# Four dense products of a graph network in one program, and degrees summed beside the attention

## What was changed

The three programs `Mix`, `Value` and `GcnProject` become one, `mix_chain`, of 100 steps: 25 tiles of k, then 25 of r, 25 of value, 25 of graph. SBUF holds two sets of weights; the chunks of the next product are loaded and split on every second step of the present one, through two raw buffers. The k pass prepares both mixed inputs of a tile: VectorE that of k, GpSimd that of r, which is stored to DRAM (`xr`) and loaded in the r pass. The transposed tile has one PSUM buffer where it had two. The graph product folds the factor dinv into its input and takes one VectorE operation for bias and scale. In the attention VectorE adds each block of `counts` to a 16-bit `total` on the first visit that loads it (25 of the 50 visits), and the degree matmuls follow at unit 77; `Value` no longer loads counts. The diff, cut to its core:

```diff
+NEW_VISITS = [v for v in range(NV) if VISITS[v][1] not in [b for _, b in VISITS[:v]]]
+SUM_UNIT = 2 * NEW_VISITS[-1] + 3
...
                     reach(sp, weighted, 4 * (v - 2))
+                    reach(sp, total_made, sum(1 for n in NEW_VISITS if n <= v - 3))
...
+                def add_total(v):
+                    n = NEW_VISITS.index(v)
+                    if n == 0:
+                        nc.vector.tensor_copy(total[:, :], cnt[:, v % 3, :]).then_inc(total_made, 1)
+                        return
+                    dve.wait_ge(total_made, n)
+                    nc.vector.tensor_tensor(total[:, :], total[:, :], cnt[:, v % 3, :], ALU.add).then_inc(total_made, 1)
+
+                def degree_steps(u):
+                    if u == SUM_UNIT - 1:
+                        dve.wait_ge(total_made, NB)
+                        nc.vector.tensor_copy(total_f[:, :], total[:, :]).then_inc(total_cast, 1)
+                    if u == SUM_UNIT + 2:
+                        dve.wait_ge(degrees_summed, 1)
+                        nc.vector.tensor_copy(degree[:, :], degrees[:, :, 0]).then_inc(degree_made, 1)
+                        dve.wait_ge(degree_made, 1)
+                        nc.vector.tensor_scalar(over[:, :], degree[:, :], PART_MAX, None, ALU.is_gt).then_inc(over_made, 1)
+                    if u == SUM_UNIT + 5:
+                        dve.wait_ge(over_summed, 1)
+                        nc.vector.reduce_max(largest[:, :], over_sums[0:1, :], AXX).then_inc(largest_made, 1)
+                        dve.wait_ge(largest_made, 1)
+                        nc.vector.tensor_copy(many[:, :], largest[:, :]).then_inc(many_made, 1)
...
                         weigh(u + 1)
+                    if u % 2 == 0 and u // 2 in NEW_VISITS:
+                        add_total(u // 2)
+                    degree_steps(u)
...
+                pool.wait_ge(degree_made, 1)
+                nc.gpsimd.tensor_tensor(dinv[:, :], degree[:, :], half[:, :], ALU.pow).then_inc(dinv_made, 1)
+                pool.wait_ge(dinv_made, 1)
...
-class Mix(Dense):
...
-class Value(Dense):
...
-class GcnProject(NormalisedDense):
...
+                    if u == SUM_UNIT:
+                        pe.wait_ge(total_cast, 1)
+                        pe.wait_ge(consts_set, 2)
+                        for b in range(NB):
+                            last = nc.tensor.matmul(degrees[:, b, :], total_f[:, b * P:(b + 1) * P], ones[:, :],
+                                                    start=True, stop=True)
+                        last.then_inc(degrees_summed, 1)
+                    if u == SUM_UNIT + 3:
+                        pe.wait_ge(over_made, 1)
+                        nc.tensor.matmul(over_sums, ones[:, :], over[:, :], start=True, stop=True
+                                         ).then_inc(over_summed, 1)
...
+PASSES = 4
+STEPS = PASSES * NB
+K_PASS, R_PASS, V_PASS, G_PASS = range(PASSES)
...
+def mix_chain(nc, sem, ident, x1, wk, wr, wv, wg, mu_r, mu_k, bias, dinv, xr, k, r, x2, h):
+
+    weights, outs = (wk, wr, wv, wg), (k, r, x2, h)
...
+        w_hi = sb("w_hi", [128, 2, KC, D], F32R)
+        w_lo = sb("w_lo", [128, 2, KC, D], F32R)
+        w_raw = sb("w_raw", [128, 2, D], F32)
+        x_hi = sb("x_hi", [128, 2, KC, P], F32R)
+        x_lo = sb("x_lo", [128, 2, KC, P], F32R)
+        op = sb("op", [P, 2, D], F32)
+        xa = sb("xa", [P, 2, D], F32)
+        xb = sb("xb", [P, 2, D], F32)
+        xc = sb("xc", [P, 2, D], F32)
+        out_sb = sb("out", [P, 2, D], F32)
+        mu = sb("mu", [P, 2, D], F32)
+        part = sb("part", [P, D], F32)
...
+        flat = ctx.enter_context(nc.psum_tensor("chain_flat", [128, KC, 128], F32))
+        acc = ctx.enter_context(nc.psum_tensor("chain_acc", [128, 2, D], F32))
...
+        def weight_chunks(s):
+
+            p, t = split_step(s)
+            if p + 1 < PASSES and t >= 2 and t % 2 == 0 and t // 2 <= KC:
+                return [(p + 1) * KC + t // 2 - 1]
+            return []
...
+                def load_w(g):
+                    p, c = divmod(g, KC)
+                    if g >= 2:
+                        sp.wait_ge(w_lo_made, g - 1)
+                    sp.dma_start(w_raw[:, g % 2, :], weights[p][c * 128:(c + 1) * 128, :]).then_inc(raw_in[g % 2], 16)
+
+                def load_early(s):
+
+                    if s >= STEPS:
+                        return
+                    p, t = split_step(s)
+                    if p == K_PASS:
+                        if t >= 2:
+                            sp.wait_ge(prepared, t - 1)
+                            sp.wait_ge(xr_made, t - 1)
+                        rows_dma(sp, xa[:, s % 2, :], x1[1 + t * P:1 + (t + 1) * P], xa_in[s % 2])
+                        rows_dma(sp, xb[:, s % 2, :], x1[t * P:(t + 1) * P], xb_in[s % 2])
...
+                def load_op(s):
+                    if s >= STEPS:
+                        return
+                    p, t = split_step(s)
+                    if p in (R_PASS, V_PASS):
+                        sp.wait_ge(flattened, s - 1)
+                        if p == R_PASS:
+                            sp.wait_ge(xr_out[t % 2], ROWS_SEM * (t // 2 + 1))
+                        else:
+                            stored(sp, t)
+                        rows_dma(sp, op[:, s % 2, :], (xr if p == R_PASS else k)[t * P:(t + 1) * P], op_in[s % 2])
...
+                load_early(0)
+                for g in range(KC):
+                    load_w(g)
+                    if g == 0:
+                        rows_dma(sp, mu[:, 0, :], mu_k.partition_broadcast(P), mu_in)
+                        rows_dma(sp, mu[:, 1, :], mu_r.partition_broadcast(P), mu_in)
+                    if g == 1:
+                        load_early(1)
+                load_early(2)
+                store_xr(0)
+                store_xr(1)
+                for s in range(STEPS):
+                    load_early(s + 3)
+                    load_op(s + 2)
+                    for g in weight_chunks(s):
+                        load_w(g)
+                    if s == R_PASS * NB:
+                        sp.wait_ge(prepared, NB)
+                        rows_dma(sp, mu[:, 0, :], bias.partition_broadcast(P), bias_in)
+                    if s >= 1:
+                        store(s - 1)
+                    store_xr(s + 2)
+                    load_late(s + 1)
...
+                for g in range(2):
+                    round_w(g)
+                round_x(0)
+                for g in range(2, KC):
+                    round_w(g)
+                for s in range(STEPS):
+                    if s + 1 < STEPS:
+                        round_x(s + 1)
+                    for g in weight_chunks(s):
+                        round_w(g)
+                    evict(s)
...
+                    for i, x in ((0, xa), (1, xb)):
+                        dve.wait_ge(rstd_made, number(s, i))
+                        nc.vector.tensor_scalar(x[:, s % 2, :], x[:, s % 2, :], moments[:, b, i, 0:1], rstd[:, b, i, :],
+                                                ALU.subtract, ALU.mult).then_inc(normed, 1)
+                    if s == 0:
+                        dve.wait_ge(mu_in, 2 * ROWS_SEM)
+                    dve.wait_ge(normed, 2 * t + 2)
+                    if s >= 2:
+                        dve.wait_ge(flattened, s - 1)
+                    nc.vector.tensor_tensor(op[:, s % 2, :], xa[:, s % 2, :], mu[:, 0, :], ALU.mult).then_inc(main_made, 1)
+                    if s >= 1:
+                        dve.wait_ge(prepared, s)
+                    nc.vector.scalar_tensor_tensor(out=part[:, :], in0=mu[:, 0, :], scalar=-1.0, in1=xb[:, s % 2, :],
+                                                   op0=ALU.add, op1=ALU.mult).then_inc(part_made, 1)
+                    dve.wait_ge(main_made, t + 1)
+                    dve.wait_ge(part_made, t + 1)
+                    nc.vector.tensor_tensor(op[:, s % 2, :], op[:, s % 2, :], part[:, :], ALU.subtract
+                                            ).then_inc(prepared, 1)
...
+                nc.vector.memset(minus_half[:, :], -0.5).then_inc(half_set, 1)
+                take_moments(0)
+                prepare(0)
+                take_moments(1)
+                for g in range(2):
+                    split_w(g)
+                split_x(0)
+                for g in range(2, 5):
+                    split_w(g)
+                prepare(1)
+                for g in range(5, KC):
+                    split_w(g)
+                take_moments(2)
+                for s in range(STEPS):
+                    if s + 1 < STEPS:
+                        split_x(s + 1)
+                    for g in weight_chunks(s):
+                        split_w(g)
+                    prepare(s + 2)
+                    if s >= 1:
+                        finish(s - 1)
+                    take_moments(s + 3)
+                finish(STEPS - 1)
...
+                def mix_r(s):
+                    if s // NB != K_PASS:
+                        return
```

(203 more changed lines are left out.)

217 lines of the change are left out of this document (added).

## The computation

```python
x1 = x + gat(layernorm(x))                      # 4 heads
n = layernorm(x1); prev = n shifted down by one row (zeros first)
r = sigmoid((mu_r * n + (1 - mu_r) * prev) @ W_r.T)
k = square(relu((mu_k * n + (1 - mu_k) * prev) @ W_k.T))
x2 = x1 + r * (k @ W_v.T)
h = layernorm(x2) @ W.T + b
deg = zeros(3125).at[row].add(1.0); dinv = deg ** -0.5
x3 = x2 + segment_sum((dinv[row] * dinv[col])[:, None] * h[col], row)
out = x3 + layernorm(x3) @ W_e[idx] + b_e[idx]
```

## Baseline

| | |
|---|---|
| time, median of 3 runs | 4416.02 us (4413.4 to 4419.05) |
| profiled execution: time | 4408.72 us |
| profiled execution: span | 4407.0 us |
| mean granted TensorE clock | 0.936 |
| PE busy | 3925.6 us (89%) |
| PEld busy (weight loads) | 3221.1 us (73%) |
| DVE busy | 2588.5 us (59%) |
| ACT busy | 1416.0 us (32%) |
| POOL busy | 1486.9 us (34%) |
| DMA | 419.50 MB, mean 95 GB/s |

### One profiled run, no edit

How to read it: one execution, slowest core, us unless ns; L and a number is a source line. 1 busy time by engine, 2 the same in 40 slices (tenths; PEclk the granted TensorE clock), 3 DMA queues, 4 the chain that set the end, 5 groups by cost and what they waited for, 6 DMA issues and landing times. The chain is left out here.

```text
span 4407.0 us, 52106 instructions
## 1 busy us (share of the span) xinstructions
PE 3925.6 (89%) x18567; PEld 3221.1 (73%) x18567; DVE 2588.5 (59%) x3763; ACT 1416.0 (32%) x1444; POOL 1486.9 (34%) x614
## 2 busy tenths in 40 slices
PE   6888689789999979996799997998898799898899
PEld 4555578678888868885688885787786577676687
DVE  6777498668888867884544441654433433433454
ACT  1111066456666645663221211100211322222100
POOL 0477689988999950000333331000000000000000
PEclk7989889889999989998899998998999899899899
DMA  8645542253222225112323224786322766764322
GB/s 251 84 50 58 70 84 51 27 110 69 49 48 49 41 58 120 48 41 86 98 81 87 88 79 119 224 236 169 103 84 77 141 108 120 130 113 87 111 85 74
DMA packets 490450, 419.50 MB, mean 95 GB/s; under 512 B 374111, under 2 KB 393288, under 8 KB 489517
## 3 DMA queue, kind: packets, MB, share of 16 engines
q1 hardware_dynamic: 313467, 416.03, 38.5%
q0 software_dynamic: 176800, 1.07, 4.4%
HBM read 293.52 MB, written 122.53 MB: 94 GB/s over the span
## 5 line engine op out<-in xcount | busy, mean ns | idle before, releaser
L1351 POOL DMA_INDIRECT counts<-gat_add,gat_cell x425 | 1229.4, 2893 | 373.5 <-issue 289.2
L1424 PE MATMUL gat_acc<-gat_xp,gat_flipped 125*125 125x257 f32 x5000 | 1232.1, 383 | 1.2 <-DMA gat_xp<-xp 0.7
L1424 PEld LDWEIGHTS gat_acc<-gat_xp,gat_flipped 125*125 125x125 f32 x5000 | 885.6, 190 | 107.1 <-ACT gat_flipped L1016 1.6
L1016 ACT ACTIVATE gat_flipped<-gat_turned 125x375 f32<-125x375 f32 (+1 forms) x800 | 372.2, 493 | 554.6 <-PE gat_turned L1412 554.6
L1412 PEld LDWEIGHTS gat_turned<-ident,gat_wt 125*125 125x125 f32 x2500 | 401.2, 190 | 189.4 <-DVE gat_wt L1271 97.3
L1412 PE MATMUL gat_turned<-ident,gat_wt 125*125 125x125 f32 x2500 | 408.0, 275 | 136.5 <-DVE gat_wt L1271 136.5
L1264 DVE SCALAR_TENSOR_TENSOR gat_wt<-gat_wt 125x3125 f32<-125x3125 f32 x100 | 341.5, 3415 | 114.8 <-ACT gat_wt L1004 114.8
L1853 PE MATMUL prop_acc<-prop_hh,prop_c_hi 125*125 125x512 f32 x1250 | 310.9, 405 | 64.6 <-ACT prop_hh L1793 56.0
L1271 DVE TENSOR_TENSOR gat_wt<-gat_wt,gat_cnt 125x1625 f32<-125x1625 f32 x200 | 347.5, 1779 | 6.4 <-ACT gat_wt L1010 6.4
L444 POOL TENSOR_TENSOR exp_x_rstd<-exp_x_var,exp_x_minus_half 125x1 f32<-125x1 f32 x25 | 13.5, 540 | 985.5 <-DVE exp_x_var L426 985.5
L1249 DVE CUSTOM_DVE_ANT_0 gat_wt<-gat_srow,gat_gone 125x3125 f32<-125x3125 f32 x100 | 341.1, 3411 | 7.6 <-DMA gat_srow<-score_rows 1.3
(11 more groups left out here) (209 smaller groups left out, 5863.7 us busy)
## 6 DMA issues: line engine op xcount, KB each, us to landing
gat_cnt<-counts SPq DMA_DIRECT2D x50, 683.6 KB
prop_cnt<-counts SPq DMA_DIRECT2D x50, 683.6 KB
val_cnt<-counts SPq DMA_DIRECT2D x25, 683.6 KB
counts<-gat_zero SPq DMA_DIRECT2D x6, 2240.0 KB
gat_x<-in_x SPq DMA_DIRECT2D x25, 448.0 KB
gat_xin<-in_x SPq DMA_DIRECT2D x50, 224.0 KB
x<-gat_x SPq DMA_DIRECT2D x50, 224.0 KB
mix_x<-x SPq DMA_DIRECT2D x25, 448.0 KB
```

Source lines behind the costliest of these rows:

```text
L1016: nc.scalar.activation(flipped[:, c % BUFS, 0:CHUNKS[c], :], turned[0:P, c % BUFS, 0:CHUNKS[c], 0:P], ACT.Copy).then_inc(chunk_flipped, 1)
L1351: nc.gpsimd.indirect_dma_start(counts, bass.IndirectOffsetOnAxis(cell[:, q:q + 1], 0), add[:, q:q + 1], None, compute_op=ALU.add).then_inc ...
L1424: last = nc.tensor.matmul(acc[0:P, j, 0:C + 1], flipped[:, c % BUFS, b - START[c], :], xps[j][:, b, :], start=(b == 0), stop=(b == NB - 1))
```

## Measured

Change in run time: +0.52%.

The kernel after the change takes 4435.35 us (median of 5 runs, 4426.0 to 4441.01) against 4413.4 us for the kernel before on the same chip (5 runs): a ratio of 1.0052, 95% interval 1.0033 to 1.0072. It is slower by some 22 us; 4344 us was predicted, with a range of 4315 to 4378.

A forecast was written before the change was run, and what follows sets the result against it. TensorE was taken to bound both changed parts, at 12.0 us a tile before and after. The terms -82 (boundaries) - 10 (start) + 10 (k pass) + 5 + 5 (attention) = -72 us gave 4344 us, range 4315 to 4378.

The forecast's parts named there:

- The boundaries between stages: Between the k, value and graph products: weights of the next product come during the present one, so 25 + 16 + 41 = 82 us go.
- The start: Start of the merged stage: 8 chunks of weights needed instead of 16 in a 47 us window; 10 us estimated back.
- The attention: Attention: 25 additions mostly hide; degree matmuls add some 5.3 us to TensorE, slower recovery after late counts about 5.
- The k pass: First 25 tiles: VectorE's 10 us and GpSimd's 8.3 us per preparation barely fit 12; 10 us charged for late tiles and chunks.
- The other side: k pass bound by normalise, GpSimd's mix, store, load, weight chunk: 16 us a tile, +100 us, about 4435 us; chance of slower 0.04.

## Review

### Why the prediction was wrong

The main cause of the measured outcome: the k pass takes 17.1 us a tile (392.3 us for the 3rd to the 25th product, 23 steps) where TensorE needs 12.0, because VectorE, which prepares each mixed input, is held up: it waits for late weight chunks, and its operations are stretched beside GpSimd's. This loses 117 us, more than the 97 us that the change gained at stage starts. With the weight chunks issued one step earlier and nothing else changed, that stretch fell from 392.3 to 321.9 us and the kernel to 0.991 of the time before; with GpSimd's mixing cut to 16 columns as well it fell to 275.9 us and 0.977.

**The boundaries between stages, 82 us to be gained: right.** 86 us went, and 75 tiles with two changes of weights ran at 11.98 us each.

**The start, 10 us to be gained: right in size.** 10.7 us came. It hides a loss: with GpSimd's mixing cut to 16 columns the start took 77.1 to 79.0 us where the kernel after has 87.7 and the kernel before 98.4, so the mixing cost some 10 us here as well.

**The attention, 10 us to be paid: not seen.** It ran 5.5 us shorter from first to last matmul and started 2.7 us later, but the same attention took 1488.2 to 1506.2 us in four other runs that shared a chip, so a cost of 10 us can neither be shown nor ruled out by these profiles. The 16-bit additions take 1.78 us, not up to 3.4. The degree matmuls take some 7.5 us of TensorE's time; the 5.3 us that the prediction took for them was VectorE's wait for the old ones.

**The k pass, 10 us to be paid: this step failed; it cost 117 us.** The prediction took 10 us of VectorE's work per preparation and 8.3 us of GpSimd's from the stage before and found that both fit into 12. Two things were left out.

The first is that the sizes came from a stage in which the two engines hardly overlapped: there GpSimd began its mixing only as VectorE came to the end of its own. Two lines of the kernel before, VectorE's last mixing operation of a tile and GpSimd's first:

```profile
2404.31 1.23 DVE L1488 TENSOR_TENSOR mix_mixed<-mix_mixed,mix_part 125x1024 f32<-125x1024 f32 x1
```

```profile
2404.92 2.90 POOL L1502 TENSOR_TENSOR mix_part<-mix_x,mix_prev 125x1024 f32<-125x1024 f32 x1 [4.06 <-PE mix_turned L358]
```

When both work on the same tile at once, VectorE's two operations take 3.4 and 3.2 us instead of 1.2, and GpSimd's three 3.4, 3.2 and 3.2 instead of 2.8, 2.4 and 2.4. VectorE's work grows by 4.2 us to some 13.7 us a step, over TensorE's 12.0. With the chunks out of the way this alone left steps of 13.74 us and a loss of 46 us (321.9 - 275.9). The Trainium skill, page "SBUF — State Buffer", section "Who interferes with whom", says that a VectorE instruction with two SBUF inputs contends with a GpSimd instruction that reads SBUF, and that the port pair the two share is an exclusive lock. The trace agrees, and shows the two taking turns: VectorE's instruction that starts at 2330.03 us ends at 2333.39, 1.07 us after GpSimd's of 2328.94 to 2332.32 (alone it takes 1.22), and GpSimd's next ends at 2335.59, 2.20 us after VectorE's (alone it takes 2.4). In the run that starts GpSimd later, a VectorE operation with one input from PSUM kept its 1.19 us inside a GpSimd operation of 2.39. By that rule the preparation with an overlap could have been priced as each of two VectorE operations waiting for one of GpSimd's.

The second is the order in two queues. The wait for a late chunk was named, but its size was not worked out along the queue: SyncE issues the chunk only behind the store that waits for GpSimd's result, it lands 6.6 us after its issue, and VectorE's next preparation stands behind its split. That is 8.3 us of standing in each of 8 pairs of steps, and 70 us in all (392.3 - 321.9). It is tied to the first: without GpSimd's full mixing, whose length the chunk's issue waits out, the late place costs 23.4 us (299.35 - 275.94). The two losses are therefore not a plain sum; removing the mixing alone gives 93 us, the late place alone 70 us, both together 116.

**The other side was named.** The prediction gave as the strongest way to a slower kernel a k pass bound by the chain of normalising, GpSimd's mix, store, load and chunk at 16 us a tile, with 4435 us, and a chance of 0.04. Its chain through GpSimd's mix, the store and the chunk is the second of the two losses; the stretching was not in it. That the time came out at 4435.35 is luck: the pass lost 117 us, not 100, the profiled attention shows none of the 10 us charged, and the boundaries gave 86 us, not 82, and these misses nearly cancel. What was wrong was the chance: "barely fits" was judged from busy times added up, not from the order of the waits.

What was not tried: a kernel that mixes all of r without the overlap and without delaying the roots. The 16-column runs took away the overlap and shortened GpSimd's chain at once, so that the 46 us are the stretching is read from durations, not shown by a run of its own. The trace with earlier chunks speaks for it: in its steps without a chunk VectorE works without a break (from 2405.4 to 2440.5 us), while GpSimd stands 2.0 us in each, waiting for VectorE.

### What to carry to other kernels

When a stage is merged so that an engine must do in one tile's time what it did in two, price its operations beside whatever will now run at the same time, not at their durations from the old stage; VectorE operations with two SBUF inputs beside GpSimd's are the case here. A prefetch belongs ahead of the waits in the issuing queue: one step of distance gave 64 us for one edited line. Its consumer can also go behind the work that feeds the bottleneck; that gave 44 us here, less because the moved split then ran beside GpSimd's mixing. Taking an overlap away by a later start is only a gain if nothing else stands behind the delayed work in its queue and the engine set free doesn't go on to wait for something else; starting GpSimd's mixing after VectorE's brought the stretched operations from 3.4 to 1.22 us and left the kernel's time where it was.

### What the runs showed of the hardware

The stretching moves with the overlap: the split of a weight chunk took 1.22 us ahead of the preparation and 3.41 us when it was moved to where GpSimd was mixing. A 16-bit addition of 125x3125 elements took 1.78 us where the one of a float total and a 16-bit block took 3.4. GpSimd's operations on 16 columns still took 1.1 to 1.3 us beside VectorE's, and each ended 0.07 to 0.08 us after the VectorE operation beside it (2319.73, 2320.89 and 2322.22 us against 2319.66, 2320.81 and 2322.15), so this reads as their wait for VectorE and not as their own length; they no longer stretched VectorE's (1.24 us).
